# Second mixture of experts: halves of the sums turned by transposes and added by VectorE, biases' product in two column halves

**Trace summary.** The page is one execution under the profiler, slowest core; times in us unless marked ns, Lnnn a source line. Parts: engine busy times, 40 slices in busy tenths (PEclk is TensorE's granted clock), DMA queues, the critical chain, the costliest instruction groups (busy, mean ns, idle before and its releaser), DMA issues. The chain is left out here.

```text
span 6014.6 us, 71959 instructions
## 1 busy us (share of the span) xinstructions
PE 4557.1 (76%) x16963; PEld 2036.5 (34%) x16963; DVE 4722.0 (79%) x4777; ACT 4037.9 (67%) x5220; POOL 3605.1 (60%) x2071
## 2 busy tenths in 40 slices
PE   8900755688777887788777877775796499999799
PEld 5600211233333333333333333334232133333244
DVE  6778558999999999999999999934223577878466
ACT  2211667888888888888888888833454177777654
POOL 4413448999999999999999999940000100000032
PEclk9999878999999999999999999985898599999899
DMA  3400553332333323333333323310000232333100
GB/s 63 63 32 11 192 196 127 111 108 97 112 117 105 112 100 114 114 105 103 110 116 110 105 100 113 100 51 11 4 0 1 80 79 73 84 74 78 25 13 16
DMA packets 196816, 500.24 MB, mean 83 GB/s; under 512 B 49847, under 2 KB 85840, under 8 KB 190872
## 3 DMA queue, kind: packets, MB, share of 16 engines
q1 hardware_dynamic: 185480, 482.07, 25.0%
q0 software_dynamic: 6272, 9.98, 1.5%
q10 hardware_dynamic: 4732, 4.60, 0.2%
HBM read 395.07 MB, written 101.47 MB: 83 GB/s over the span
## 5 line engine op out<-in xcount | busy, mean ns | idle before, releaser
L1214 POOL TENSOR_TENSOR scan_hg<-scan_h,scan_guard 128x1024 f32<-128x1024 f32 x768 | 1800.1, 2357 | 39.8 <-DVE scan_h L1295 9.8
L1295 DVE TENSOR_TENSOR_SCAN scan_h<-scan_decay,scan_ps_b 128x1024 f32<-128x1024 f32 x768 | 1750.4, 2279 | 26.0
L961 PE MATMUL scan_ps_y<-scan_ch,ident 128*128 128x512 f32 x3072 | 1507.4, 615 | 25.4 <-issue 13.9
L1221 POOL TENSOR_TENSOR scan_ch<-scan_hg,scan_c_rows 128x1024 f32<-128x1024 f32 x512 | 1207.1, 2358 | 0.0
L1188 ACT ACTIVATE scan_guard<-scan_after,scan_bias,scan_A 128x1024 f32<-128x1024 f32 x768 | 918.5, 1235 | 306.9 <-POOL scan_hg L1214 303.4
L931 PE MATMUL scan_ps_b<-scan_bc,scan_sel 96*128 96x512 bf16 x1536 | 476.2, 392 | 698.2 <-DVE scan_h L1295 629.7
L1289 DVE TENSOR_TENSOR scan_ps_b<-scan_du,scan_ps_b 128x1024 f32<-128x1024 f32 x768 | 924.8, 1204 | 8.7 <-PE scan_ps_b L931 5.8
L1182 ACT ACTIVATE scan_decay<-scan_delta,scan_A 128x1022 f32<-128x1022 f32 x768 | 829.1, 1138 | 79.8 <-DVE scan_h L1295 67.0
L961 PEld LDWEIGHTS scan_ps_y<-scan_ch,ident 128*128 128x128 f32 x3072 | 602.9, 197 | 563.1 <-issue 461.3
L2251 DVE TENSOR_REDUCE attn_peaks<-attn_ps_row 128x2 f32<-128x1024 f32 x512 | 622.2, 1223 | 202.3 <-PE attn_ps_row L2056 191.0
L2202 ACT ACTIVATE attn_probs<-attn_ps_col 128x512 f32<-128x512 f32 x1024 | 552.7, 592 | 221.8 <-PE attn_ps_col L2066 210.2
(11 more groups left out here) (376 smaller groups left out, 6901.2 us busy)
## 6 DMA issues: line engine op xcount, KB each, us to landing
scan_c_rows<-scratch_c SPq DMA_DIRECT2D x512, 512.0 KB, 3.7
scratch_q<-attn_parts SPq DMA_DIRECT2D x96, 192.0 KB, 3.0
attn_qs<-scratch_q SPq DMA_DIRECT2D x32, 576.0 KB
attn_ks<-scratch_k SPq DMA_DIRECT2D x96, 192.0 KB
scratch_bc<-pre_parts SPq DMA_DIRECT2D x16, 576.0 KB
target<-in_L_attn_edge_index SPq DMA_DIRECT2D x32, 256.0 KB, 3.4
scratch_u<-pre_u SPq DMA_DIRECT2D x16, 512.0 KB, 2.7
scratch_gate<-pre_gate SPq DMA_DIRECT2D x16, 512.0 KB, 3.4
```

The lines of the kernel that those rows point to most:

```text
L961: last = nc.tensor.matmul(ps_y[:, q, :], w["ident"][:], ch[n % LAG][:, q, :], start=n == 0, stop=n == DST - 1)
L1214: nc.gpsimd.tensor_tensor(hg_of(n)[:], h[n % H_RING][:], guard[n % RING][:], ALU.mult).then_inc(multiplied, 1)
L1221: nc.gpsimd.tensor_tensor(ch[n % LAG][:], hg_of(n)[:], c_rows[c_slot(n)][:], ALU.mult).then_inc(pool_weighted, 1)
L1295: vec.tensor_tensor_scan(h[n % H_RING][:].rearrange("p s t -> p (s t)"), decay[n % RING][:].rearrange("p s t -> p (s t)"), ps_b[n % 2][:]. ...
```

**Starting point.**

| | before |
|---|---|
| median of 3 (lowest to highest) | 6015.31 us (6013.04 to 6017.69) |
| the profiled execution's own time | 6016.82 us |
| its span in the profile | 6014.6 us |
| PE busy, whole span | 4557.1 us (76%) |
| DVE busy, whole span | 4722.0 us (79%) |
| ACT busy, whole span | 4037.9 us (67%) |
| last stage, first work after its start | about 5698 us |
| last stage, one slot, 5837.00 to 5846.10 | PE 8.59, DVE 6.28, ACT 4.76, POOL 3.11 us busy; granted clock 1.00 |

**Reference program.**

```python
def _moe(tokens, router_w, w1, b1, w2, b2):      # tokens 16384 x 64, 8 experts
    logits = tokens @ router_w.T
    probs = softmax(logits, axis=-1)
    rw, re = top_k(probs, 2)
    rw = rw / maximum(rw.sum(-1, keepdims=True), 1e-12)
    combine = zeros((N, E)).at[arange(N)[:, None], re].set(rw)
    out = tokens
    for e in range(E):
        h = gelu(tokens @ w1[e] + b1[e])
        y = h @ w2[e] + b2[e]
        out = out + combine[:, e:e + 1] * y
    return out
h = h + _moe(layernorm(h), ...)
```

**Patch.**

`halves` is turned chunk by chunk with a transpose against the identity, so `ps_o` holds 128 columns per chunk, and VectorE adds first the lower and then the upper 64 to `H`, the second addition waiting for the first. The biases' product is made in two parts: columns 0 to 255 into the lower half of `ps_e`, columns 256 to 511 into the upper half. `twice` and its load are gone.

```diff
-        twice = s.one("twice", [P, D])
...
-            (twice[:], w["stacked_identity"]),
...
-        ps_o = s.bank("ps_o", [P, C, D])
+        ps_o = s.bank("ps_o", [P, C, P])
...
                 for q in range(pairs):
                     nc.tensor.matmul(ps_e[q % 2 * D:(q % 2 + 1) * D, :], w2[:, q, :], hg[q][k % 2][:],
-                                     start=(q < 2), stop=(q == pairs - 1))
-                nc.tensor.matmul(ps_e[0:D, :], b2[:], gT[k % 2][:], start=False, stop=True).then_inc(halved, 1)
+                                     start=(q < 2), stop=False)
+                for u in range(2):
+                    part = slice(u * L // 2, (u + 1) * L // 2)
+                    last = nc.tensor.matmul(ps_e[u * D:(u + 1) * D, part], b2[:], gT[k % 2][:, part],
+                                            start=False, stop=True)
+                last.then_inc(halved, 1)
...
-                last = nc.tensor.matmul(ps_o[:, c, :], halves[:, c * P:(c + 1) * P], twice[:], start=True, stop=True)
+                last = nc.tensor.transpose(ps_o[:, c, :], halves[:, c * P:(c + 1) * P], w["ident"][:])
...
-                    vec.tensor_tensor(rows3(H, g0, C), rows3(H, g0, C), ps_o[:], ALU.add).then_inc(added, 1)
+                    vec.tensor_tensor(rows3(H, g0, C), rows3(H, g0, C), ps_o[:, :, 0:D], ALU.add).then_inc(half_added, 1)
+                    wait(vec, half_added, through(i, k - 1))
+                    vec.sem_inc(passed, 1)
+                    vec.tensor_tensor(rows3(H, g0, C), rows3(H, g0, C), ps_o[:, :, D:], ALU.add).then_inc(added, 1)
```

More of the change, by code:

```diff
@@ L2341, in gelu_experts @@
         halved, halves_ready = s.counter("halved"), s.counter("halves_ready")
-        out_done, added, written = s.counter("out_done"), s.counter("added"), s.counter("written")
+        out_done, half_added, added, written = (s.counter(n) for n in ("out_done", "half_added", "added", "written"))
         block = s.block()
```

**After the run.** Change in run time: +0.34%.

The changed kernel took 6036.60 us (median of 7 runs, 6029.58 to 6042.65), the kernel before 6015.31 us on the same chip (7 runs, 6013.04 to 6020.36). The ratio is 1.0034, with a 95% interval of 1.0022 to 1.0045: slower by some 20 us. The profiled execution took 6036.60 us, its span is 6034.8 us. Everything ahead of the last stage is unchanged and ended 2 us later in this execution; from ScalarE's first `moe_rstd`, near the start of the last stage, to the end of the span it was 315.7 us before and 333.7 us after.

A forecast was written before the change was run, and what follows sets the result against it. The prediction took a loop through VectorE, as long as TensorE's, to bound the last stage's 9.1 us slot; +0.43 - 0.37 gave some +0.06 us a slot, 2 us in 32 slots: 6017 us, range 6006 to 6026.

The forecast's parts named there:

- TensorE's products are not the limit: Last stage: TensorE does about 0.8 us less a slot, but another loop is as long; TensorE as true limit: some 5995 us.
- a second loop: Last stage: scores, first output chunk, gates 2 and 3, gates' copy, addition, choices, tanh; as long as TensorE's chain.
- the saving on the bias product: TensorE, last stage: 0.85 us should become about 0.43 on two column halves; the saving ends in the wait for x.
- the 0.37 us that the loop was to give back: Second loop, each slot: first output chunk 0.2 us shorter, TensorE's backlog before scoring up to 0.17 us shorter.
- +0.43 for the second addition: VectorE, each slot: a second addition of 0.41 us plus a wait on the first, about 0.43 us added.
- 0.2 us of the first output product: TensorE on the second loop: the change removes about 0.2 us of the first output chunk in each slot.
- 0.17 us of TensorE's backlog before the scores: TensorE on the second loop: the change removes up to 0.17 us of backlog before scoring in each slot.
- the credit: The -0.37 us a slot set against the second addition's +0.43 us on the second loop.

**Why the prediction was wrong.**

The prediction was 6017 us, no change, with a range of 6006 to 6026. Measured were 6036.60 us, 20 us slower.

**The main cause is the second addition on VectorE with its wait for the first; it lies on the loop that sets the slot, the time for one of the 32 sequences, and next to nothing on that loop got shorter in exchange.** With that addition left out and all else changed, the kernel took 6014.65 us, 0.9997 of the kernel before; with an addition made twice and nothing else changed it took 6032.47 us, 1.0026. Moved to a place where VectorE waits for ScalarE anyway, both additions together made the kernel no slower (6014.05 us, 0.9994).

**Right: TensorE's products are not the limit.** The prediction held that a second loop, through VectorE's small operations and ScalarE, was as long as TensorE's and that the saving on the bias product would end in a wait. With that product alone made in halves, the kernel took 0.9998 of the time of before; in the kernel without the second addition it fell from 0.85 to 0.43 us, and the slot stayed at 9.14 us. In the changed kernel TensorE stood idle instead, 0.64 us before the first layers. Even before the change TensorE wasn't always busy: in each slot it stood idle for some 0.54 us before it spread the first gates, until ScalarE's copy of them had ended, which itself had waited for VectorE's.

**Wrong, the failing step: the 0.37 us that the loop was to give back.** The sum was +0.43 for the second addition and -0.37 us for what TensorE would do sooner: 0.2 us of the first output product and 0.17 us of TensorE's backlog before the scores. The loop had been drawn from `moe_gap`, the last operation of the choice of experts, through the scores, the first output chunk and the gates of the third and fourth pair of experts (gate 2 and gate 3, VectorE's products with the gelu) to VectorE's copy of the next gates. Gate 2 did come earlier, by 0.16 us (3.74 to 3.58 us after the end of `moe_gap`, medians), and gate 3 ended at 4.96 in place of 5.12 us. But the gates' copy started at 5.01 instead of 5.04 us. It waits also for the transposes of the gates, and those for GpSimd's splitting of the combination, a branch from the same `moe_gap` that was just as long: 2.24 us to the combination, 1.96 us in GpSimd, 0.2 us to the transposes and 0.64 us to the copy. The change doesn't touch that branch. It had been visible in the kernel before (start us, us, operation):

```profile
5843.47 0.24 POOL L2391 TENSOR_TENSOR moe_cur<-moe_rest,moe_rounded 128x32 f32<-128x32 f32 x1
...
5843.86 0.60 PE L2444 MATMUL moe_ps_t<-ident,moe_cur 128*72 128x128 f32 x4
5843.88 0.68 DVE L2588 TENSOR_TENSOR moe_hg<-moe_h,moe_ps_g 128x512 f32<-128x512 f32 x1
...
5844.50 0.69 DVE L2612 COPY moe_gT<-moe_ps_t 72x512 f32<-72x512 f32 x1
```

GpSimd's `moe_cur` ended 0.15 us before the transposes started, and these ended at 5844.46, gate 3 at 5844.56: two branches of one length. Two runs show that the credit was nothing. The addition made twice, with TensorE's work as before, and the changed kernel with its bias product whole again differ in the transposes; in the second gate 2 comes 0.10 us earlier, and yet the copy starts 5.00 and 4.99 us after `moe_gap` on average, and the slot is 9.64 us in both. Without the second addition the copy did start 0.05 us earlier than before (5.07 to 5.02 us, means), but the leg of the choices gave that back (3.14 to 3.18 us), and the slot was 9.14 us as before. One of the two sizes behind the credit was wrong as well: TensorE had no backlog before the scores, their weight loads started 2.01 us after the gap's end both before and after.

**Wrong in size: the second addition was put at 0.43 us and took 0.62.** 0.33 us of that are work, by the run without the wait. The wait on the first addition, and the edge of the unrolled loop, where the leg from the first addition to the next choice is 1.13 us and not 0.90, make up the rest, 0.29 us. One 0.41 us operation behind another was taken as 0.41 us and a little; but 0.33 us is what an independent one costs, as the next starts before the last has ended, and a dependent one costs 0.56. At full clock 0.50 us of the 0.62 reach the slot (9.14 to 9.64 us), as the other legs shorten by 0.12 together.

**Not seen: the clock.** In the profiled execution TensorE fell to 1.2 GHz for short stretches that met seven slots of the 32. Each of them came out 0.4 to 0.8 us longer, all of it before the gates' copy: some 4 us in all, 0.16 us in the mean of the 23 middle slots. With the bias product whole again there was none of that in the profile; by time the two kernels can't be told apart (1.0034 and 1.0030). So this term is shown in the profiles and not in the measured times, and what makes the clock fall stays open.

The sum by the profiles: 32 slots at 0.66 us are 21 us (the stage as a whole grew by 18.0 us, since its first and last slots differ); of the 0.66 us 0.25 are the addition's work net of what the later choices gain, 0.25 its wait and 0.16 the clock.

**What to carry to other kernels.**

Even when the chain of waits runs through one engine only, look for the place where that engine still stands idle, and ask of each wait which other branch ends just before it: here gate 3 and the gates' transposes ended within 0.1 us of each other. A cut on one of two equal branches gives nothing, while an operation added where they have joined costs almost in full. Price an operation by the distance from start to start of its neighbours, and a dependent one on the same engine by the dependent distance, here 0.56 against 0.33 us. An operation that must be added to the busy engine belongs where that engine waits for another: here the same two additions made the kernel 20 us slower at the slot's end and not slower at all in VectorE's wait for the gelu of the next slot.

**What the runs showed of the hardware.**

- A VectorE operation on two SBUF tensors that met a GpSimd product ended when that did. With the additions moved, the comparison of the scores took 0.59 us in place of 0.19: it started 0.07 us after GpSimd's product of 0.61 us and ended 0.05 us after it. In the kernel before, one that started 0.40 us after such a product took 0.26 us and also ended 0.05 us after it. In the same slot the addition (one input in SBUF, one in PSUM) and a reduction with one SBUF input ran beside the same product and took their usual 0.41 and 0.17 us. The Trainium skill says in "SBUF — State Buffer", section "Who interferes with whom", that a VectorE instruction with two SBUF inputs contends with a GpSimd instruction that reads SBUF, and that the port pair they share is an exclusive lock. These numbers agree.
- Waiting for the engine's own last write costs, although the order of the two is the same: additions 0.56 us apart with the wait, 0.33 us without. The Trainium skill, "VectorE: DVE Perf Modes", section "The DRAIN you can't avoid", reports that for eight tensor copies in a row a semaphore after each cost nothing extra, and adds that a next operation that is not held starts earlier. For these additions the semaphore did cost, 0.23 us; the measurement decides.
- A lower clock came with the changed kernel. From 5745 to 5990 the granted clock stayed at 1.00 in the kernel before (TensorE busy for 230.6 us of 245), with the bias product whole (219.4 us) and with the second addition not waiting (214.0 us); it was 0.99 with the bias product alone in halves (228.0 us), with one stretch at 1.2 GHz, and 0.95 in the changed kernel, which has the same products as the kernel with the second addition not waiting, in a longer slot. In the slow stretches the product that spreads a gate took 0.63 us, not 0.38. TensorE never waited for more than 0.9 us at a time there. Over whole executions the mean granted clock was 0.923 to 0.927 in the seven runs of the changed kernel, 0.927 to 0.929 in the seven with the bias product whole and 0.926 to 0.929 in the ten with the second addition not waiting. What the clock follows stays open.
